# Last stage of a graph and mixture-of-experts kernel: the two experts' results of a tile are added on VectorE instead of in TensorE's accumulation

**Profiler page.** One profiled execution on the slowest core, in us unless ns is written; L12 is line 12 of the kernel. 1 busy time (PEld: TensorE's weight loads), 2 busy tenths in 40 slices (PEclk: granted clock), 3 DMA queues, 4 the chain that ended last, 5 costly groups with the idle time before them and its releaser, 6 DMA issues. The chain is left out here.

```text
span 872.8 us, 24394 instructions
## 1 busy us (share of the span) xinstructions
PE 727.8 (83%) x7911; PEld 506.4 (58%) x7911; DVE 569.3 (65%) x1894; ACT 558.9 (64%) x1156; POOL 382.4 (44%) x408
## 2 busy tenths in 40 slices
PE   2999999999589999559999953899985699999982
PEld 1566666666323333136666631677765598888882
DVE  4688888887625554555555525899975467777762
ACT  2677777777567777257777723577654467777771
POOL 4565665565205666700000018778710024444444
PEclk9999999999689999779999985555555699999997
DMA  3911110100000111236666731111100577777771
GB/s 90 235 40 36 36 30 24 36 18 2 24 1 26 40 37 40 76 119 222 229 237 231 269 113 44 39 34 34 38 1 0 214 257 279 274 270 264 268 264 37
DMA packets 99703, 98.86 MB, mean 113 GB/s; under 512 B 18444, under 2 KB 71604, under 8 KB 99640
## 3 DMA queue, kind: packets, MB, share of 16 engines
q1 hardware_dynamic: 94576, 88.89, 30.4%
q0 software_dynamic: 4096, 8.40, 3.1%
q10 hardware_dynamic: 968, 0.79, 0.3%
HBM read 20.71 MB, written 14.16 MB: 40 GB/s over the span
## 5 line engine op out<-in xcount | busy, mean ns | idle before, releaser
L564 POOL TENSOR_TENSOR WORK<-WORK,NEGH 128x4 f32<-128x4 f32 (+1 forms) x144 | 116.1, 810 | 207.7 <-DVE WORK L989 131.3
L638 POOL DMA_INDIRECT WORK<-rows_out,POS x64 | 63.6, 994 | 165.9 <-DMA rows_out<-XN 148.4
L1220 DVE TENSOR_TENSOR XN<-XN 128x512 f16<-128x512 f32 x72 | 49.9, 692 | 54.8 <-ACT XN L838 54.8
L1432 PE MATMUL PS<-WORK,XN 128*128 128x128 f16 (+1 forms) x544 | 80.2, 210 | 0.0
L1433 PE MATMUL PS<-WORK,XN 128*128 128x128 f16 (+1 forms) x544 | 79.6, 208 | 0.0
L1434 PE MATMUL PS<-WORK,XN 128*128 128x128 f16 (+1 forms) x544 | 79.4, 207 | 0.0
L742 ACT ACTIVATE WORK<-PS 128x512 f16<-128x512 f32 x64 | 38.2, 597 | 51.7 <-PE PS L1434 51.2
L776 ACT ACTIVATE WORK<-X,WORK 128x128 f32<-128x128 f32 x128 | 52.6, 489 | 29.0 <-DVE WORK L1005 29.0
L622 POOL DMA_INDIRECT rows_in<-XN,POS x64 | 62.4, 975 | 18.7 <-issue 17.7
L924 ACT ACTIVATE PS<-PS 128x512 f32<-128x512 f32 x64 | 37.6, 588 | 49.6 <-PE PS L1434 49.5
L835 ACT ACTIVATE XN<-PS,FB 128x512 f32<-128x512 f32 x72 | 48.8, 678 | 29.5 <-PE PS L1434 29.5
(11 more groups left out here) (306 smaller groups left out, 2636.8 us busy)
## 6 DMA issues: line engine op xcount, KB each, us to landing
WORK<-WEXP SPq DMA_DIRECT2D x72, 288.0 KB, 2.5
XN<-WEXP SPq DMA_DIRECT2D x64, 256.0 KB, 2.4
WORK<-WEXP SPq DMA_DIRECT2D x32, 256.0 KB, 2.4
XN<-rows_in SPq DMA_DIRECT2D x72, 64.0 KB, 1.8
rows_out<-XN SPq DMA_DIRECT2D x18, 256.0 KB, 2.9
X<-x SPq DMA_DIRECT2D x16, 256.0 KB, 2.7
WEXP<-WEXP SPq DMA_DIRECT2D x16, 256.0 KB, 2.3
SLOT<-WEXP SPq DMA_DIRECT2D x16, 256.0 KB, 2.3
```

The costliest lines, as they stand in the source:

```text
L564: nc.gpsimd.tensor_tensor(dst, src, NEGH[:, 0:k], ALU.pow).then_inc(s_out, 1)
L638: nc.gpsimd.indirect_dma_start(out=C_Y[g.parity][:, t], out_offset=None, in_=ROWS_OUT[:, :], in_offset=bass.IndirectOffsetOnAxis(ap=POS[:, ...
L1220: nc.vector.tensor_tensor(S_HL[q.parity][:, c], S_H[:, c], S_HH[q.parity][:, c], ALU.subtract).then_inc(S["h_lo"], 1)
L1432: nc.tensor.matmul(dst, lhs[0], rhs[0], start=start, stop=False)
```

**Starting point.**

| | us |
|---|---|
| median of three runs | 874.08 |
| the profiled execution, time | 874.57 |
| the profiled execution, span | 872.8 |
| TensorE busy in the whole span | 727.8 |
| VectorE busy in the whole span | 569.3 |
| from 700 to 860 us: TensorE busy | 146.16 |
| from 700 to 860 us: VectorE busy | 110.81 |
| from 700 to 860 us: ScalarE busy | 113.07 |
| from 700 to 860 us: GpSimd busy | 72.65 |

**Computes.**

```python
top_w, top_i = jax.lax.top_k(rw_tok, K)          # K = 2, the same two experts for all nodes of a graph
top_w = jax.nn.softmax(top_w, axis=-1)
h = jax.nn.gelu(jnp.einsum('nd,edf->enf', xf, W1) + b1[:, None, :], approximate=False)
y = jnp.einsum('enf,efd->end', h, W2) + b2[:, None, :]
w_dense = jnp.zeros((N, E), x.dtype).at[jnp.arange(N)[:, None], top_i].add(top_w)
out = jnp.einsum('ne,end->nd', w_dense, y).reshape(B, S, D)
out = _layer_norm(out + x, gamma, beta)
```

**Modification.** VectorE gets one more operation per tile. It adds the two weighed results into a new buffer, after the low-half subtraction of its step. TensorE's sum of a tile waits for that addition and has three products instead of four. The weighing of tile n waits until the addition of tile n-2 has read its buffer.

```diff
+        D_ADDED = [d.take(P) for _ in range(2)]
...
             def d_weigh(g, t):
                 n = g.tile(t)
                 dve.wait_ge(DD["y"], n + 1)
-                reached(dve, DD["sum"], n - 1)
+                reached(dve, DD["added"], n - 1)
...
+            def d_add(g, t):
+                n = g.tile(t)
+                dve.wait_ge(DD["yw"], n + 1)
+                reached(dve, DD["sum"], n - 1)
+                first, second = (D_WEIGHTED[t % 2][:, e].rearrange("p b n -> p (b n)") for e in range(TOPK))
+                nc.vector.tensor_tensor(D_ADDED[t % 2], first, second, ALU.add).then_inc(DD["added"], 1)
...
                     if g.live():
                         d_lo(g, t)
+                    if g2.live():
+                        d_add(g2, t2)
                     if t == 3 and g.plus(-1).live():
                         d_stats(g.plus(-1))
...
             def d_sum(g, t):
                 n = g.tile(t)
-                pe.wait_ge(DD["yw"], n + 1)
+                pe.wait_ge(DD["added"], n + 1)
...
-                nc.tensor.matmul(dst, D_WEIGHTED[t % 2][:, 0].rearrange("p b n -> p (b n)"), IDENT[:], start=False, stop=False)
-                nc.tensor.matmul(dst, D_WEIGHTED[t % 2][:, 1].rearrange("p b n -> p (b n)"), IDENT[:], start=False, stop=True).then_inc(DD["sum"], 1)
+                nc.tensor.matmul(dst, D_ADDED[t % 2], IDENT[:], start=False, stop=True).then_inc(DD["sum"], 1)
```

More of the change, by code:

```diff
@@ L378, in build @@
             "copied", "copied_half", "h", "hi", "lo",
-            "y", "yw", "sum",
+            "y", "yw", "added", "sum",
             "mv", "veps", "rstd", "nb", "norm",
```

**Outcome.** The edit cost 1.5% of the run time.

The changed kernel takes 886.4 us (median of four, 884.35 to 890.38), the kernel before 874.02 us: a ratio of 1.0149, 95% interval 1.0108 to 1.0190. It is 12.4 us slower. The forecast was no change, 874.2 us, with a range up to 878.0 us.

The account below looks back on a forecast made before the run. The prediction took SyncE's weight-fetch issue, 10.6 us per group, to bound the last stage, so TensorE's saving gives nothing. 874.1 - 0 + 0.2 for one addition ahead of the last statistics: about 874.2 us, range 871.5 to 878.0.

Parts of the forecast that it names:

- the full clock: Last stage: TensorE runs at its full granted clock, 1.00, busy 9.4 to 9.8 us of each 10.3 us.
- That SyncE paced the stage before: Last stage: SyncE never waits while issuing weight fetches and stores; 16 groups of 10.6 us are the stage.
- a wait for weights: Ahead of a group's first product TensorE awaits the weight fetch, landed 2.4 us after issue; its saving lengthens this wait.
- the 0.28 us: TensorE's sum: the next instruction starts 0.22 to 0.28 us after the dropped product, taken as the saving per tile.
- That VectorE's group would fit, at 10.2 us: Last stage: VectorE with four additions needs 10.2 us per group, inside SyncE's 10.6 us.
- VectorE's 9.4 us without waits: Last stage before the change: VectorE needs some 9.4 us per group without its waits.
- four additions of 0.2 us: VectorE's new work per group: 128x128 additions of about 0.2 us each, half of the 128x256 row's 0.42.
- That TensorE's wait of about 1.2 us per group would be paid from slack: At a group's first tile TensorE's sum waits about 1.2 us for the addition, paid from saved products and old waits.
- the 1.1 us of the prediction: TensorE's work saved per group by the dropped products, 4 x 0.28 = 1.1 us.
- 0.5 us or more: TensorE's old waits per group, available besides the product saving to pay for the wait ahead of the sum.
- The way to the other side: An addition costs 0.42 us with dispatch; VectorE's group takes 11.1 us, 0.5 over SyncE's; end 882 us; slower had 0.22.

**Why the prediction was wrong.**

**The main cause.** VectorE's part of a group became too long: the additions themselves, and the time that its copies and additions stand still beside GpSimd's operations. TensorE, whose sum waits for the addition, stood still ahead of its sums for 25.9 us in the 14 middle groups instead of 1.1 us; its work fell by only 8.2 us (137.8 to 129.6) and its waits for weights by some 6 us. A group of four tiles took 11.27 us instead of 10.56 us. Three kernels show that VectorE's load is what matters. With the addition made where the change puts it, but used by nobody and with TensorE's two products kept, the kernel was 1.19 per cent slower than before; the whole change costs 1.49 per cent. With VectorE's weight copy cut to half its columns the changed kernel lost only 0.54 per cent, and with GpSimd's operations cut short in both kernels the change cost 0.49 per cent.

**A part of it came by way of TensorE's clock.** In the changed kernel the granted clock fell to half (1.2 instead of 2.4 GHz) twice for 3.41 us within the 14 groups, each time after two waits of TensorE of 1.8 to 2.2 us ahead of its sums; in the kernel before it never fell there. By an estimate from the traces this is 2.2 to 3.4 us of the 9.9 us that the groups lost. The prediction took the full clock for granted in the changed kernel, too.

**That SyncE paced the stage before: this agrees with the traces.** The prediction said that the stage ran at the rate at which SyncE issues the weight fetches, 10.6 us per group, and that TensorE's saving would vanish in a wait for weights. The groups took 10.56 us. TensorE did get faster where nothing held it, by 0.17 us per tile (2.34 to 2.17 us from sum to sum), less than the 0.28 us that the prediction took from the gap between the two products. None of it reached the end.

**That VectorE's group would fit, at 10.2 us: this is the step that failed.** The prediction took VectorE's 9.4 us without waits and added four additions of 0.2 us. The 0.2 us is right: the operation after an undisturbed addition starts 0.20 us after it. The missing term is what VectorE loses beside GpSimd. The 64 copies took 45.1 us instead of 35.0 us, 0.63 us more per group, and the additions themselves took 22.1 us instead of 64 x 0.28 = 17.9 us, 0.26 us per group. Added to the prediction's sum this makes 10.2 + 0.63 + 0.26 = 11.1 us, but that is too much, because the 9.4 us count as work a standstill ahead of a weighing that is in part a wait for TensorE. In the changed kernel VectorE still waited 8.7 us for ScalarE in the 14 groups (18.3 us before), so it needed at most (157.8 - 8.7) / 14 = 10.65 us per group: level with SyncE's 10.6 us, not clearly over it. Its room was used up, and what it came late became TensorE's wait. The rows before already had this in them: the copies took 35.0 us where 64 x 0.42 = 26.9 us would do, and the prediction carried that sum along as if it were fixed.

**What it was that slowed the copies.** A copy that began at 782.40 us, beside a GpSimd operation of 782.13 to 783.40 us, ended at 783.68 us: 1.28 us for what takes 0.42 us alone. With GpSimd's three operations per group cut to an eighth of their columns, no copy was over 0.58 us and no addition was long. The same cut in the kernel before gives a ratio of 0.9953, in the changed kernel 1.0002: the change then costs 0.49 per cent, against 1.49 with GpSimd whole. In the traces 14 groups then differ by 5.3 us, against 9.9 us. So about half of the loss (by the traces) to two thirds (by the ratios) needs GpSimd's long operations; the split is no finer than that, as the 0.49 per cent may be anything from nothing to 0.8. The Trainium skill, "SBUF — State Buffer", section "SBUF: two separate sides", says that VectorE and GpSimd share a pair of SBUF ports as an exclusive lock for whole instructions, which VectorE needs in its faster two-port modes or when it reads two inputs from SBUF while GpSimd's operation reads SBUF. The traces agree: copies and additions, which read and write SBUF alone, stood still until GpSimd's operation had ended, and the subtraction, which reads one input from PSUM, kept its 0.68 us.

**That TensorE's wait of about 1.2 us per group would be paid from slack: only partly so.** The kernel before, with nothing changed but that each sum also waits for the low half two tiles later, had just this wait, 16.8 us in the 14 groups or 1.2 us in each. It was 0.77 per cent slower, but with its four products it had no saving to pay with. In the changed kernel the wait was 25.9 / 14 = 1.85 us. Against it stood 4 x 0.17 = 0.7 us from the products instead of the 1.1 us of the prediction, and 0.4 us from shorter waits for weights, where it took 0.5 us or more. The place of the addition alone does not explain the 1.85 us: with the addition moved directly behind the weighing the changed kernel was still 1.16 per cent slower (0.30 to 2.03). With VectorE's weight copy cut to half its columns TensorE still waited 22.8 us ahead of the sums of the 14 groups, and the kernel lost only 0.54 per cent, in a trace in which the clock stayed at 1.00.

**The way to the other side.** The prediction named a VectorE group of 11.1 us and an end at 882 us, if an addition cost 0.42 us. That the groups took 11.27 us is close to it by luck. The additions were as cheap as hoped (0.20 us), the copies beside them were not, and VectorE itself needed no more than 10.65 us.

**What stays open.** Of the last 0.5 per cent, which remain with GpSimd's work cut or with the copy halved, it is not separated how much is the addition's late place and how much VectorE's own 0.8 us per group. The wait alone (0.77 per cent) is of that size, but its trace also has long copies (44.0 us in all). The early addition together with light GpSimd work was not tried. Nor is it shown what made the clock fall: the changed kernel with the halved copies had waits of up to 1.7 us ahead of its sums and kept 1.00 in these groups. How often it falls in executions that were not traced is not known. And the loss of 1.49 per cent and the ratios of the other kernels are from different sets of runs, with the kernel before at 874.02 us and at 870.76 to 871.38 us.

**What to carry to other kernels.**

Before moving work from TensorE to VectorE, write down the cycle of every engine in that stage, SyncE's issues included, and compare the new sum of the receiving engine with the slowest of the others: here 10.6 us was the line, and VectorE went from at most 9.3 us to at most 10.65 us, which left it no room. An engine need not be over the line to cost time, if another one waits for it once per group. Take that sum from measured means and look at the spread of each group: a copy with 0.42 us median and 1.2 us maximum is not a fixed cost, it grows when more of the engine's time lies beside GpSimd. A displayed wait is not a loss in itself; take work off the engine behind it and see whether the time moves. And read the granted clock of the whole stage in every trace, not of two stretches: here two falls of 3.41 us hid behind a clock of 1.00 in the stretches looked at.

**What the runs showed of the hardware.**

- A copy of 128x1024 half-precision numbers inside SBUF takes 0.42 us alone and mostly 1.0 to 1.5 us when it meets a GpSimd operation of 1.3 us; it ends about 0.3 us after that operation. A single-precision addition of 128x128 takes 0.28 us alone and up to 1.22 us in the changed kernel.
- The copy's length then hardly matters: with half the columns an undisturbed one takes 0.28 us, and the ones beside GpSimd still took up to 1.35 us.
- Ahead of one weighing in each group VectorE stands still, for 0.65 to 1.9 us in the middle groups of the kernels before and after. At this place it reads the numbers of the chosen experts into registers. The profile before puts this down to TensorE (1.35 us at 781.92 us), the one after at the same place to "issue" (1.31 us at 778.71 us); how much of it is the reading and how much a wait for TensorE is not separated. None of the busy shares has it.
- TensorE's granted clock fell to half (from 2.4 to 1.2 GHz) for 3.41 us at a time within the last stage: twice in 14 groups of the kernel after, never in the same groups of the kernel before. With the same products in 14 groups TensorE was busy 129.6 us with the two falls and 126.0 us in a kernel without one.
